# Gate projection and silu moved to the front of the kernel, kept in DRAM; gate-stage projections with tokens on the output partitions

## The diff under test

The projection of z is made at the end of the front stage's matmuls, from the normalized image that lies there: two matmuls for each of eight rows of tiles (`gate_rows`), with PSUM banks 0, 3 and 1. ACT takes their silu between its convolution work (`silu_z`, placed by `Z_AFTER`), SyncE stores the result to DRAM, and loads it again in the gate stage. The turning of x, the projection of z and its silu leave the gate stage. The two projections to 96 channels now take the tokens as the stationary operand, 128 at a time, so their results have tokens on partitions; the four kinds of transposes and the two copies of ACT are gone. The variance is a matmul with one moving column for each 128 tokens. POOL's gate writes to a buffer of its own (`gv`) and no longer waits for the squares; `unrotate` stands ahead of `collect`, and `gate` ahead of `inverse_deviation`. The moved declarations of buffers and semaphores are left out of the diff.

```diff
--- before.py
+++ after.py
@@ -69,9 +69,10 @@
 NSLOT = 4
 IN_HI, IN_LO = ([(r, min(step, HALF + 2 - r)) for r in range(0, HALF + 2, step)] for step in (7, 6))
 N_IN = len(IN_HI) + len(IN_LO)
-N_LOADS = 8
+N_LOADS = 9
 N_CONV = 4
-N_LATE = 14
+N_LATE = 13
+Z_AFTER = {3: 3, 6: 2, 8: 1, 11: 2}
 ENGINES = 5
...
@@ -432,6 +435,8 @@
                     load_c(nx, 1)
                 def pre(ch, nx):
                     store_bc(ch)
+                    for p in range(2):
+                        wait_apart(sp, z_stored[p], 16 * NCH)
                     prepare(ch, nx)
                 chunks(sp, lambda ch, nx, then, kind: prepare(nx, then) if nx else None, pre)
                 wait_apart(sp, du_done, 2 * K * NCH)
@@ -441,6 +446,12 @@
                 for part in x_loaded:
                     wait_apart(sp, part, 2 * 16)
                 rendezvous(sp, 1)
+                for r in range(NCH):
+                    if r >= 2:
+                        wait_apart(sp, d_g, 2 * r - 2)
+                        wait_apart(sp, d_pb, r - 1)
+                    sp.dma_start(zv[r % 2][0], z_dram[0:DLO, r * T:(r + 1) * T]).then_inc(z_loaded[r % 2], 16)
+                    sp.dma_start(zv[r % 2][1], z_dram[DLO:DI, r * T:(r + 1) * T]).then_inc(z_loaded[r % 2], 16)
                 rendezvous(sp, 2)
                 for m in range(NCH // 2):
                     for par in range(2):
@@ -455,6 +466,10 @@
                 for pr in range(NPR):
                     sp.dma_start(f_dram[par][pr].rearrange("(p f) -> p f", p=P), b_both[:, 0:TROW]).then_inc(zeroed, 16)
             sp.wait_ge(zeroed, 16 * 2 * NPR)
+            for r in range(NCH):
+                sp.wait_ge(z_silu, 2 * r + 2)
+                sp.dma_start(z_dram[0:DLO, r * T:(r + 1) * T], z_st[r % 2][0]).then_inc(z_stored[r % 2], 16)
+                sp.dma_start(z_dram[DLO:DI, r * T:(r + 1) * T], z_st[r % 2][1]).then_inc(z_stored[r % 2], 16)
             rendezvous(sp, 0)
             image()
         @block.gpsimd
@@ -494,10 +509,12 @@
 
                 def gate(r):
                     n, p = r, r % 2
-                    pool.wait_ge(d_sq, n * 2 + 2)
-                    pool.wait_ge(d_sz, n * 2 + 2)
+                    pool.wait_ge(z_loaded[p], r // 2 * 32 + 32)
+                    if r >= 2:
+                        pool.wait_ge(d_pw, n - 1)
                     for z in range(2):
-                        pool.tensor_tensor(yv[p][z], yv[p][z], zv[p][z], ALU.mult).then_inc(d_g, 1)
+                        pool.wait_ge(d_cen, n * 2 + z + 1)
+                        pool.tensor_tensor(gv[p][z], yv[p][z], zv[p][z], ALU.mult).then_inc(d_g, 1)
 
                 def inverse_deviation(r):
                     n, tokens = r, slice(r * QT, (r + 1) * QT)
@@ -512,9 +529,9 @@
                     pool.tensor_tensor(xa[:, tokens, 0:D], cen[:, tokens, :], wide(ln_rstd, tokens), ALU.mult).then_inc(ln_scaled, 1)
                 gate(0)
                 for r in range(NCH):
-                    inverse_deviation(r)
                     if r + 1 < NCH:
                         gate(r + 1)
+                    inverse_deviation(r)
                     if r >= 2:
                         scale(r - 2)
                 scale(NCH - 2)
...
+
+            def silu_z(r):
+                p = r % 2
+                if r >= 2:
+                    act.wait_ge(z_stored[p], r // 2 * 32)
+                for v in range(2):
+                    act.wait_ge(z_made, 2 * r + v + 1)
+                    act.activation(z_st[p][v], (bank(3 * p), bank(1)[0:DHI, :])[v], ACT.Silu).then_inc(z_silu, 1)
...
-                def normal(r):
-                    n, p = r, r % 2
-                    act.wait_ge(d_xt, n + 1)
-                    act.activation(xn[p], bank(4 * p + 3)[0:D, :], ACT.Identity, scale=gsm[:, 3:4], bias=gsm[:, 4:5]).then_inc(d_xn, 1)
-
-                def gates(r):
-                    n, p = r, r % 2
-                    for z in range(2):
-                        act.wait_ge(d_z, n * 2 + z + 1)
-                        act.activation(zv[p][z], bank(4 * p + 1 + z)[0:(P, DHI)[z], :], ACT.Silu).then_inc(d_sz, 1)
-
                 def squares(r):
                     n, p = r, r % 2
+                    if r >= 2:
+                        act.wait_ge(d_pw, n - 1)
                     for z in range(2):
                         act.wait_ge(d_cen, n * 2 + z + 1)
                         act.activation(sqv[p][z], yv[p][z], ACT.Square).then_inc(d_sq, 1)
 
-                def save_bypass(r):
-                    n, p = r, r % 2
-                    act.wait_ge(d_pb, n + 1)
-                    act.activation(o_b[p], bank(4 * p + 1)[0:D, :], ACT.Copy).then_inc(d_ob, 1)
-
-                def save_out(r):
-                    n, p = r, r % 2
-                    act.wait_ge(d_pw, n + 1)
-                    act.activation(o_w[p], bank(4 * p + 3)[0:D + 1, :], ACT.Copy).then_inc(d_ow, 1)
-
                 def square_centered(i):
                     act.wait_ge(ln_centered, i + 1)
                     act.activation(xa[:, LN_GROUPS[i], 0:D], cen[:, LN_GROUPS[i], :], ACT.Square).then_inc(ln_squared, 1)
-                normal(0)
-                normal(1)
-                double(0, 0)
-                double(0, 1)
-                shift(0)
-                gates(0)
-                double(1, 0)
+                for r in range(2):
+                    double(r, 0)
+                    double(r, 1)
+                    shift(r)
                 squares(0)
-                save_bypass(0)
-                double(1, 1)
-                shift(1)
-                gates(1)
                 for r in range(NCH):
-                    save_out(r)
                     if r + 2 < NCH:
                         double(r + 2, 0)
-                        normal(r + 2)
+                        double(r + 2, 1)
+                        shift(r + 2)
                     if r + 1 < NCH:
                         squares(r + 1)
-                    if r + 2 < NCH:
-                        double(r + 2, 1)
-                    if r + 1 < NCH:
-                        save_bypass(r + 1)
-                    if r + 2 < NCH:
-                        shift(r + 2)
-                        gates(r + 2)
                     if r:
                         square_centered(r - 1)
                 square_centered(NCH - 1)
@@ -784,13 +776,16 @@
                 save_in(i)
             act.wait_ge(conv_loaded, 16 * N_CONV)
             act.wait_ge(in_saved, N_IN)
-            n = 0
-            for (kind, c), products in zip(PLACED, PRODUCTS_BEFORE):
+            n, r = 0, 0
+            for i, ((kind, c), products) in enumerate(zip(PLACED, PRODUCTS_BEFORE)):
                 for _ in range(products):
                     multiply(n)
                     n += 1
                 silu_lo(c) if kind == "lo" else silu_hi(c)
-            assert n == len(PRODUCTS)
+                for _ in range(Z_AFTER.get(i, 0)):
+                    silu_z(r)
+                    r += 1
+            assert n == len(PRODUCTS) and r == NCH
             act.wait_ge(w_loaded, 16 * N_LOADS)
             act.activation(expA[:], expA[:], ACT.Exp).then_inc(w_act, 1)
             act.wait_ge(w_act, 1)
@@ -845,6 +840,15 @@
                     mm = pe.matmul(bank(c).rearrange("p (r w) -> p r w", w=W), wconv[:, t, :],
                                    xT_img[:, c * ROWS + dy:c * ROWS + dy + ROWS, dx:dx + W], start=(t == 0), stop=(t == 8))
                 mm.then_inc(conv_done, 1)
+
+            def gate_rows(r):
+                rows = xT_img[:, 1 + r * ROWS:1 + (r + 1) * ROWS, 1:W + 1]
+                if r >= 2:
+                    pe.wait_ge(z_silu, 2 * r - 3)
+                pe.matmul(bank(3 * (r % 2)).rearrange("p (r w) -> p r w", w=W), w_z[:, 0:DLO], rows, start=True, stop=True).then_inc(z_made, 1)
+                if r >= 1:
+                    pe.wait_ge(z_silu, 2 * r)
+                pe.matmul(bank(1)[0:DHI, :].rearrange("p (r w) -> p r w", w=W), w_z[:, DLO:DI], rows, start=True, stop=True).then_inc(z_made, 1)
             def image():
 
                 def pair_free(ch, item, nx=None, then=None):
@@ -961,78 +965,51 @@
                     wait_apart(pe, part, 2 * 16)
                 pe.wait_ge(late_folded, 11)
 
-                def turn_x(r):
-                    n, p = r, r % 2
-                    if r >= 2:
-                        pe.wait_ge(d_ow, n - 1)
-                    for q in range(QT):
-                        mm = pe.transpose(bank(4 * p + 3)[0:D, q * P:(q + 1) * P], x_again[:, r * QT + q, :], ident[:, :])
-                    mm.then_inc(d_xt, 1)
-
-                def project_z(r):
-                    n, p = r, r % 2
-                    pe.wait_ge(d_xn, n + 1)
-                    if r >= 2:
-                        pe.wait_ge(d_ob, n - 1)
-                    pe.matmul(bank(4 * p + 1), wz[:, 0:DLO], xn[p], start=True, stop=True).then_inc(d_z, 1)
-                    if r >= 2:
-                        pe.wait_ge(d_x1, n - 1)
```

(105 more changed lines are left out.)

## The computation

```python
# layer 0, for each of 8 images of 64 x 64 tokens, D_MODEL = 96, D_INNER = 192
xz = gn(x) @ in_proj_w.T                      # xh and z, 192 channels each
xh, z = split(xz)
xc = silu(depthwise_conv3x3(xh) + conv_b)     # then four scans of 4096 steps over xc
y  = sum of the four scans, brought back to the order of the image
mu = y.mean(-1); var = ((y - mu) ** 2).mean(-1)
yn = (y - mu) * rsqrt(var + 1e-5) * ln_w + ln_b
x  = x + (yn * silu(z)) @ out_proj_w.T
# layer 1: linear attention and an fp8-rounded feed-forward on layer-normed tokens
```

## Baseline

| what | before |
|---|---|
| time, median of 3 (lowest to highest) | 1367.08 us (1366.45 to 1387.46) |
| the profiled execution: its own time, span of its slowest core | 1382.37 us, 1380.5 us |
| busy share of the span: PE, DVE, ACT, POOL | 85%, 81%, 59%, 68% |
| front stage, to the first matmul of the scans | to 101.8 us |
| gate stage, from the end of the scans to the first matmul of the attention | 1183 to 1304 us |
| 256 KB stores of delta to DRAM, issue to landing | 2.8 us |
| 128 KB stores of delta to DRAM, issue to landing | 4.3 us |

### Its profile

The page is one execution under the profiler, slowest core; times in us unless marked ns, Lnnn a source line. Parts: engine busy times, 40 slices in busy tenths (PEclk is TensorE's granted clock), DMA queues, the critical chain, the costliest instruction groups (busy, mean ns, idle before and its releaser), DMA issues.

```text
span 1380.5 us, 63173 instructions; the slowest of 8 cores (1356.1 to 1380.5 us)
## 1 busy us (share of the span) xinstructions
PE 1166.9 (85%) x27884; PEld 638.2 (46%) x27884; DVE 1119.6 (81%) x1185; ACT 818.7 (59%) x1246; POOL 939.2 (68%) x534
## 2 busy tenths in 40 slices
PE   6925888889888998888998898888889888799685
PEld 3413545445445555455555454454455444132373
DVE  3781889989999999998898998899998889356356
ACT  3464656666666666666666665566666544478135
POOL 2622877888888888887887787778887777125320
PEclk8965999999999999999998999999999889689755
DMA  5004755445555544555444455555555544000001
GB/s 143 1 0 97 157 127 124 123 124 132 134 145 144 140 125 124 138 138 134 125 124 123 129 126 124 124 136 138 131 149 130 119 128 101 0 1 1 0 0 47
DMA packets 142348, 145.04 MB, mean 105 GB/s; under 512 B 67599, under 2 KB 102032, under 8 KB 142076
## 3 DMA queue, kind: packets, MB, share of 16 engines
q1 hardware_dynamic: 142076, 141.00, 40.7%
HBM read 122.57 MB, written 18.35 MB: 102 GB/s over the span
## 4 chain that ended last, share of the span: by engine, by line
POOL 52%; issue 31%; PE 7%; DVE 4%; ACT 2%; SPq 1%; DMA 1%; POOLq 1%; DVEq 0%; ACTq 0%
POOL arena L280 45%; POOL arena L479 4%; POOL arena L500 1%; PE ps L1079 1%; DVE arena L266 1%; POOL arena L534 1%; DVE u_hi L1189 1%; PE ps L829 1%; PE ps L1042 1%; POOL arena L505 1%; DVE arena L1351 1%; PE ps L1090 1%; SPq L360 1%; POOL arena L510 0%; ACT arena L760 0%
## 5 line engine op out<-in xcount | busy, mean ns | idle before, releaser
L1224 DVE TENSOR_TENSOR_SCAN arena<-arena,ps 128x512 f32<-128x512 f32 x768 | 909.0, 1252 | 127.8 <-PE ps L906 96.1
L280 POOL TENSOR_TENSOR arena<-arena 128x1024 f32<-128x1024 f32 x384 | 761.6, 1990 | 219.5 <-DVE arena L1224 219.2
L906 PE MATMUL ps<-arena 64*32 64x128 f32 x24576 | 502.8, 290 | 122.7 <-DVE arena L1224 63.6
L642 ACT ACTIVATE arena<-arena,expA 128x512 f32<-128x512 f32 x768 | 489.4, 715 | 150.4 <-PE ps L916 149.6
L906 PEld LDWEIGHTS ps<-arena 64*32 64x32 f32 x24576 | 383.4, 109 | 373.9 <-issue 369.9
L916 PE MATMUL ps<-arena,gather 128*32 128x512 f32 x1536 | 270.8, 633 | 3.8 <-POOL arena L280 3.8
L620 ACT ACTIVATE arena<-ps 128x256 f32<-128x256 f32 x64 | 31.5, 492 | 168.1 <-PE ps L888 167.9
L869 PE MATMUL ps<-u_lo,xw_lo 128*128 128x512 f32 x128 | 73.5, 657 | 25.9 <-ACTq L149 25.9
L916 PEld LDWEIGHTS ps<-arena,gather 128*32 128x32 f32 x1536 | 45.5, 111 | 86.0 <-issue 77.8
L870 PE MATMUL ps<-u_hi,xw_hi 128*128 128x512 f32 x128 | 66.7, 603 | 0.0
L479 POOL TENSOR_TENSOR arena<-arena,u_hi 128x512 f32<-128x512 f32 x32 | 41.1, 1285 | 34.9 <-ACT arena L598 34.9
(11 more groups left out here) (154 smaller groups left out, 876.1 us busy)
## 6 DMA issues: line engine op xcount, KB each, us to landing
arena<-delta_rows SPq DMA_DIRECT2D x384, 128.0 KB, 3.4
arena<-b_runs SPq DMA_DIRECT2D x256, 128.0 KB, 3.2
arena<-c_rows SPq DMA_DIRECT2D x256, 128.0 KB, 3.5
delta_rows<-arena SPq DMA_DIRECT2D x32, 256.0 KB, 2.8
b_runs<-arena SPq DMA_DIRECT2D x256, 4.0 KB
delta_rows<-arena SPq DMA_DIRECT2D x32, 128.0 KB, 4.3
b_runs<-arena SPq DMA_DIRECT2D x4, 512.0 KB, 6.3
arena<-in_x SPq DMA_DIRECT2D x4, 384.0 KB, 7.1
```

The lines of the kernel that those rows point to most:

```text
L280: return eng.tensor_tensor(ch.weighed(s)[:, :, flip], ch.span(s)[:, :, flip], c_row[:, :, flip], ALU.mult)
L642: act.activation(ch.span(s, a), delta_rep[:, g, :], ACT.Exp, scale=expA[:, ch.k, i:i + 1]).then_inc(decay_ready, 1)
L906: mm = pe.matmul(to, du_t[ch.par][rows, k, g * CW:(g + 1) * CW], spots[rows, j, :, :], start=True, stop=True)
L1224: dve.tensor_tensor_scan(ch.span(s, a)[:, flip], ch.span(s, a)[:, flip], driven[:, :, a][:, flip], before, ALU.mult, ALU.add).then_inc(sca ...
```

## Expected

PE was taken to bound the gate stage; seven row periods save 17 us, opening about 8, end about 3, together 28. With 7 us lost in front: 1367 - 28 + 7 = 1346 us, range 1332 to 1364.

## Timing with the edit

New time over old: 1.034, so slower.

| | before | changed |
|---|---|---|
| time, median | 1368.05 us | 1419.31 us (1408.53 to 1423.82) |
| ratio to before, 95% interval | | 1.034 (1.030 to 1.039): slower |
| mean granted clock, by core | 0.896 to 0.916 | 0.861 to 0.874 |
| front, to the first matmul of the scans, median of 8 cores | 100.9 us | 107.8 us |
| gate stage, last matmul of the scans to first of the attention, median of 8 cores | 117.6 us | 165.3 us |

The front lost 7 us and the gate stage 48. Their sum, 55 us, is a little above the 51 us of the medians; the scans between them differ by several us from execution to execution, and the profiled execution of before was itself 14 us above its median.

The account below looks back on a forecast made before the run.

Parts of the forecast that it names:

- What bounds the stage: Steady gate stage: PE is the bound, 45.0 busy of 45.0 us, against DVE 29.7, ACT 33.7, POOL 23.0.
- The clock: Gate stage: PE was at full clock before; half clock was named only for PE idle between short pieces.
- The price of a short piece: Gate stage matmuls: about 0.125 us each, from the Gram matmuls at clock 0.66; a row at most some 8 us of PE.
- The rival: Gate stage: PE idle between short pieces stays at half clock, row some 13 us, about 1376 us; slower by over 2%: chance 0.03.
- DVE's part of a row: Gate stage, each row of tiles: DVE keeps its 7.4 us, within a row taken as 8.8 us.
- The opening and the end of the stage: Gate stage: about 8 us leave the chain ahead of the first gate, about 3 us at the end.
- The front: Front stage: added projections and silus delay the placing and the rendezvous; 7 us charged.
- the placing: Front, DVE's placing: three rows ahead of ACT's last three products delay it by about 5 us.
- the last silus: End of the front on ACT: the last two rows add 2 us ahead of the rendezvous.
- The 16 projections: Front: 16 matmuls projecting z are nearly free, as PE has nothing to do from 77 to 102 us.
- Loads from DRAM: Gate stage: loads of the gates are two rows ahead and stay hidden.

## Afterwards

### Why the prediction was wrong

The prediction was 1346 us, a gain of 28 us in the gate stage and a loss of 7 in the front. Measured were 1419 against 1368 us. The main cause: with the projections and the variance made of 48 short matmul pieces for each row of tiles, over 128 and 64 rows in turn, PE ran the whole gate stage at a granted clock of 0.50 and took 18.8 us for a row instead of 11.3; the stage went from 118 to 165 us. With the same number of matmuls, the short ones all over 128 rows (the 64-row halves filled up with zeros), the stage took 110 us and the kernel 1362 us, as long as the kernel before: 8 us less in the stage than before, and 7 more in the front.

- **What bounds the stage.** The prediction read PE as the bound, from 45.0 busy of 45.0 us. That was right and stayed right: 45.0 of 45 us after, with DVE, ACT and POOL all less busy than before.
- **The clock: the step that failed first.** The prediction took the row at full clock and named the half clock as the way to the other side, but expected it only if PE idled between pieces. PE did not idle: the clock was 0.50 with PE busy for all of 45 us. Eight long matmuls put at the start of the stage raised the clock for a moment (0.74, then 0.56, then 0.50) and left the stage at 165 us. With four more in each row the clock was 1.00 behind them and fell to 0.50 within the same row, while PE was busy without a gap (0.67 in the mean). What kept it down was therefore in the stream of pieces, not a gap. The number of short pieces alone does not decide it: with zero rows in the 64-row halves the same number of them let the clock rise for part of the stage. Which property of the stream decides stays open. The Trainium skill, "Perfetto Trace Analysis", section "Identifying the Most-Contended Engine", warns that matmul busy time is a poor measure of how near PE is to its limit; the trace agrees, 100% busy at half clock where 45 us hold 2.4 rows, so about ten long pieces and 115 short ones.
- **The price of a short piece: mis-sized.** The prediction took 0.125 us from the Gram matmuls, the first of the attention, which made some 8 us of PE for a row. Measured were, for a piece of 96 columns, 0.335 us at half clock (0.67 for a matmul of two pieces) and 0.195 at full. The Gram matmuls have one row height throughout. Here 128 and 64 rows alternate, and the weight load then begins only with its own matmul and not under the one ahead of it. With the halves filled up with zeros to 128 rows the same matmul took 0.43 us at half and 0.22 at full clock, and a row at a clock of 0.95 took 8.1 us: the 8 us hold for a stream of one height at full clock. That they fit so well is in part luck, as the Gram stretch ran at a mean clock of 0.66 and its weight loads fill 97 columns instead of 128. With the same matmuls in another order, four of each height together, a row took 15.4 instead of 18.8 us and the stage 138 us. Taking away most of the changes of height is thus worth 3.4 us of a row and 27 us of the stage, at half clock. The Trainium skill, "TensorE: Matmul & The Clock Gate", section "Step-by-step: what each phase is for", says that PE draws a weight load ahead of running matmuls where the row groups do not conflict or the load goes to the background buffer. The runs show the load drawn ahead or not by whether the height stays or changes; which resource conflicts they do not show.
- **How much is the clock.** With the pieces that the kernel with four more long matmuls in each row showed at full clock (bypass 3.2 us, variance 2.3, mean 2.1, and the out projection taken like the bypass, 3.2) the changed row would be about 10.8 us. That is an estimate from rows of different stretches; it puts some 8 of the 18.8 us on the clock, and it says that even at full clock the new row would hardly have beaten the 11.3 us of before.
- **The rival was priced too low.** For a row at half clock the prediction gave some 13 us, 48 pieces at 0.227 us and the mean at its full-clock 2.1 us. At half clock the mean takes 4.0 us, so its own terms make 14.9 us; the row with zeros took 14.6 us at that clock, and the alternation adds the rest up to 18.8.
- **DVE's part of a row.** The prediction kept it at 7.4 us. DVE's two additions that bring y back now run beside POOL's gate for their whole length and took 1.77 and 1.75 us in a row, against 1.13 and 0.68 before, when the gate ended 0.6 us after the first of them began; POOL's two products took 3.25 us instead of 2.50. This costs nothing at 18.8 us for a row, but adds 1.7 us to DVE in a row that was to take 8.8.
- **The opening and the end of the stage.** Forecast were 8 and 3 us less. Seven periods at 18.83 instead of 11.26 us make 53 us more, and the stage grew by 48, so opening and end together gave 5.
- **The half that moves the gates: the gain was not there either.** Alone, with the old projections, it took 1389 us against 1362, not the gain that removing two long matmuls and a transposition from a PE-bound row suggests. Two things were overlooked. A chain stands right below PE's bound: out projection, mean, centering, POOL's gate, out projection again, 11.2 us even at full clock. And PE, relieved, waits in that chain and its clock falls: 0.69 over the stage, with 0.50 in the stretches behind a wait. Two long matmuls that nobody reads, for each row, brought the clock to 1.00, the stage from 130 to 111 us and the time to 1363 us, with more work. Of the 27 us between 1389 and 1362, stage and front explain about 20 by their medians. The stage also differed from core to core, from 123 to 144 us, and the time goes by the slowest core; the rest stays open.
- **The front: right in size, and roughly in its parts.** Forecast were 5 us of delay for the placing and 2 us for the last silus. Measured were 7.3 us: the convolution's last silu ended 3.7 us later, at 103.4 us against 99.7, and the last two rows of gates took 3.6 us more. The 16 projections were not quite free, as the forecast had them: they took 2.0 us each at half clock, and ACT waited for one of them for 1.3 of the last 3.6 us.
- **Loads from DRAM.** Forecast to stay hidden, and they did: PE has no idle time in the rows of the stage.

### What to carry to other kernels

A matmul over few columns is priced by its weight load, by the row height of the matmul ahead of it and by the clock that its own stream is granted: read all three from a stretch of the same form, and take no price from a stream of one height for a stream that alternates. Group equal heights, or fill up with zero rows, before counting pieces. When work is taken from PE in a stage that it bounds, find the chain just below and ask whether PE will then wait: a saving that makes PE wait can cost its clock, and more than it saved.

### What the runs showed that was not expected

- PE was busy without a gap for over 100 us and was still granted 0.50: 45.00 of 45.00 us at 0.50 in the changed kernel.
- Other short pieces did bring the clock up. In the kernel before, the 64 pieces of the Gram matmuls, all over 128 rows, began at 0.50, and the clock rose to 1.00 within them:

```profile
1305.00:1309.00 4.00, 4.00 (x27) 4.00 (x26) 0.00 (x0) 0.00 (x0) 0.00 (x0) 0.50 0.02 4
1310.00:1312.00 2.00, 2.00 (x27) 2.00 (x26) 0.00 (x0) 0.00 (x0) 0.00 (x0) 1.00 0.00 0
```
- Added work made a kernel faster: 16 unread matmuls of 512 columns took the kernel with the moved gates and the old projections from 1389 to 1363 us.
- A change between 128 and 64 rows costs 0.24 us for each matmul at half clock (0.67 against 0.43) and 0.17 at full (0.39 against 0.22).
- DVE and POOL took longer side by side: in the changed kernel a DVE addition over 64 partitions took 1.75 us beside POOL's products and 0.68 in the first row, ahead of them.
- Zero rows let the clock rise for part of the stage (0.84 and 0.73 in two of its stretches), while the same matmuls grouped by height, without them, stayed at 0.50. Why 64 rows of zeros should do that is open.
